# Deep stream: one output projection for two tiles, with 256 moving columns

## The chip, the cores and the metric

The kernel runs on one core of one Trainium2 chip. The metric is the device time of one execution in microseconds. Before the change it was 3288.2 us, the median of three runs (3286.59 to 3291.44).

The core has five engines that run their own instruction lists and meet through semaphores: PE (matrix multiply; its weight loads are shown apart as PEld), DVE (vector), ACT (scalar functions and evictions from PSUM), POOL (a second elementwise engine) and SP (here only a DMA queue). PE writes to PSUM, in eight banks of 128 partitions by 512 float32 values.

## The reference

The input `x` is 4 sequences of 512 tokens, 128 wide, in float32. Four blocks of cross attention and feed-forward come first; the change does not touch them. The last feed-forward, `_L3_ffn_ref`, is itself a transformer of six layers, and that is the deep stream:

```
for i in range(DEPTH):                       # 6
    x = attn_layer(shift_tokens(x), Wqkv[i], q_scale[i], k_scale[i], Wo[i]) + x
    x = ffn_layer(shift_tokens(x), ln_g[i], ln_b[i], W1[i], b1[i], W2[i], b2[i]) + x

def attn_layer(x, Wqkv, qs, ksc, Wo):        # 16 heads of 64
    q, k, v = split(x @ Wqkv)
    q = l2norm(q) * qs;  k = l2norm(k) * ksc
    q, k = rotary(q), rotary(k)
    out = local_attention(q, k, v)           # windows of 32 tokens, each sees itself and the one before
    return out @ Wo                          # 1024 -> 128
```

`out @ Wo` and the `+ x` behind it are what the change regroups. `ffn_layer` normalises, multiplies to a value and a gate of 341 each, applies gelu to the gate, and multiplies back to 128.

## The kernel before, in words

`x` stays in SBUF, transposed: 128 partitions of features, 2048 columns of tokens. A tile is 128 tokens (TT), so a layer has 16 tiles (TL) and the stream 96. The feed-forward works on blocks of four tiles, 512 tokens (BT).

All engines walk one table, `slots`. Its rows are (kind, lag, part). In turn n an engine meets each row in order and does that kind of step for tile n + lag, if the step is its own; `due` says for which tile, or that there is none. So while q and k of tile n are computed (lag 0), the scores are those of tile n - 2, the softmax those of n - 3, the projection that of n - 4, and the feed-forward belongs to the block that begins at tile n - 7, n - 8 or n - 9. Kinds that begin with f are due only where that tile number is a multiple of four. Every engine works strictly down its list: what stands behind a waiting instruction waits too.

The steps and lines around the change, in the order of a turn:

- `exp` (ACT, L1169): exponent of the centred scores; it waits for `sub` on DVE (L1247), which stands near the end of the turn before, behind `sim` (PE, L1055) and `max` (DVE, L1242).
- `qk` parts 0 to 3 (PE, L1015): a 128 x 512 matmul for q or k, alternating between banks 0 and 1. Part k needs DVE's rotary products (`uw`, L1233 and L1237) of the part two before to be done with the bank. ACT squares each (`sq`, L1154), DVE sums them (`n2`, L1208).
- `rs` (ACT, L1157 and L1159): the root for the norm, after DVE's `clamp` (L1211).
- `tr` (PE, L1022; eviction ACT, L1182): transposes of q and k. `v` (PE, L1031): the value matmuls. `pt` (PE, L1065): transposes of the probabilities. `ot` (PE, L1089): transposes of the attention's output. These four kinds share banks 2 and 3 as a ring: a use may start when ACT has evicted the use two before it (L1182, semaphore `ring_ev`).
- `wo` (PE, L1099): the projection, eight 128 x 128 weights against the eight chunks of the transposed output `oT`, summed in bank 7. A float32 matmul stands as two passes in the trace, so a tile has 16. It waits for the evicted `ot`, for bank 7 to be free of the last addition (`lblk`) and of the feed-forward's last value (`fh`), and for its weights.
- `fback` (PE, L238): transposes the normalised tokens back; it needs `fapp` (DVE, L258).
- `add` (DVE, L1266): adds bank 7 to `x`.
- `fg` (PE, L1117 gate into bank 6, L1121 value into bank 7): the value part waits for the additions that the table puts before it. `fstt` (DVE, L1280) joins gate and value. `fdown` (PE, L1129) is the down projection.
- `pv` (PE, L1078), `out` (DVE, L1259), `fin` (PE, L232), `fxf` (ACT, L1165): probabilities times values, their scaling, and the way into the feed-forward's norm.

`deep(...)` and `DEEP_PLACE` give each buffer its columns in one SBUF arena. `carry_wait` puts an instruction in front that increments a semaphore on which nothing waits.

Of the kernel before, what the change touches and what calls it, by code (L numbers as in the profile page):

```python
# [19 lines left out]
ALU = mybir.AluOpType  # L20
AX = mybir.AxisListType

SLACK = 16
D = 128
NB, BT = 4, 512
TT = 128
# [24 lines left out]
def program(nc, A, out, x_dram, cw_dram):  # L51
    ctx = ExitStack()
    with ctx:
# [14 lines left out]
        x = sb("x", [D, TOK])  # L68
# [109 lines left out]
        lotok = deep("otok")  # L178
        oT = deep("oT").rearrange("p (c n) -> p c n", c=8)
        fhid = deep("hid").rearrange("p (a n) -> p a n", a=3)  # L180
# [12 lines left out]
        def carry_wait(eng):  # L193


            eng.sem_inc(s["carried"], 1)
# [743 lines left out]
        TL = NB * NT  # L940
# [17 lines left out]
        def due(turn, kind, lag):  # L958

            tile = turn + lag  # L960
            if kind[0] == "f" and tile % SEQ:
                return None
            return tile
# [41 lines left out]
        def stream_pe(pe, L, J, kind, k):  # L1005
# [85 lines left out]
            elif kind == "wo":  # L1091
                if first:
                    pe.wait_ge(d["lo"], 16 * lay + 16)
                pe.wait_ge(s["ring_ev"], SLACK + ring_no(L, ("ot", J, 1)) + 1)
                pe.wait_ge(s["lblk"], SLACK + T)
                pe.wait_ge(s["fh"], SLACK + L * 3 * NB + wo_at[J])
                carry_wait(pe)
                for c in range(8):
                    mm = pe.matmul(ps[7][:, 0:TT], wlo[:, c * 128:(c + 1) * 128], oT[:, c, :],  # L1099
                                   start=(c == 0), stop=(c == 7))  # L1100
                mm.then_inc(s["ly"], 1)
            elif kind == "fin":
                pe.wait_ge(s["xs_ffn"], SLACK + I + 1)
                pe.wait_ge(s["fblk"], SLACK + I)
                pe.wait_ge(s["xn"], SLACK + DEEP + I)
                ln_pe_in(pe, DEEP + I, xf, 6)
            elif kind == "fback":
                ln_pe_back(pe, DEEP + I, 6)
            elif kind == "fg":
                w = DCH[k]  # L1110
                if first and k == 0:
                    pe.wait_ge(d["ffn"], 48 * lay + 48)
                pe.wait_ge(s["xn"], SLACK + DEEP + I + 1)
                if k:
                    pe.wait_ge(s["gelu"], SLACK + 3 * I + k)
                carry_wait(pe)
                pe.matmul(ps[6][0:w, :], w1[:, DI + 128 * k:DI + 128 * k + w], xnT,  # L1117
                          start=True, stop=True).then_inc(s["f_mm"], 1)
                pe.wait_ge(s["fh"], SLACK + 3 * I + k)
                pe.wait_ge(s["lblk"], SLACK + L * TL + val_at[(J, k)])  # L1120
                pe.matmul(ps[7][0:w, :], w1[:, 128 * k:128 * k + w], xnT,  # L1121
                          start=True, stop=True).then_inc(s["f_mm"], 1)
            elif kind == "fdown":
                pe.wait_ge(s["gelu"], SLACK + 3 * I + 3)
                pe.wait_ge(s["fh"], SLACK + 3 * I + 3)
                carry_wait(pe)
                for kk in range(3):
                    w = DCH[kk]
                    mm = pe.matmul(ps[6][:, :], w2[0:w, kk * D:(kk + 1) * D], fhid[0:w, kk, :],  # L1129
                                   start=(kk == 0), stop=(kk == 2))  # L1130
                mm.then_inc(s["fy"], 1)

        def stream_act(act, L, J, kind, k):
# [26 lines left out]
            elif kind == "fxf":  # L1160
                act.wait_ge(s["lblk"], SLACK + 4 * I + 4)
                act.wait_ge(s["ln_in"], SLACK + DEEP + I)
# [7 lines left out]
            elif kind in ("tr", "v", "pt", "ot"):  # L1170
# [3 lines left out]
                if kind == "v":  # L1174
                    dst, src = vo[:, 2 * t + k, :], bank[:, :]
                elif kind == "tr":
                    dst = qT[:, t % 2, four, :] if k < 2 else kT[:, four, t * TT:(t + 1) * TT]
                    src = by_four(bank[:, :])
                else:
                    dst = (ptl if kind == "pt" else oT)[:, four, :]  # L1180
                    src = by_four(bank[:, :])
# [20 lines left out]
        def stream_dve(dve, L, J, kind, k):  # L1202
# [60 lines left out]
            elif kind == "add":  # L1263
                at = J % TL * TT
                dve.wait_ge(s["ly"], SLACK + T + 1)
                dve.tensor_tensor(x[:, at:at + TT], ps[7][:, 0:TT], x[:, at:at + TT], ALU.add)\  # L1266
                   .then_inc(s["lblk"], 1)
# [35 lines left out]
        def stream_sp(sp, L, J, kind, k):  # L1303
# [24 lines left out]
            elif kind == "wo" and last:  # L1328
                sp.wait_ge(s["ly"], SLACK + T + 1)
                carry_wait(sp)  # L1330
# [133 lines left out]
        def _(pe):  # L1464
# [17 lines left out]
DEEP_PLACE = dict(kT=(0, 4096), vo=(4096, 4096), ve=(8192, 4608), qT=(12800, 2048), tabs=(14848, 6144),  # L1482
                  qks=(20992, 768), p=(21760, 2048), sq1=(23808, 512), wqkv=(24704, 3072), wlo=(27776, 1024),
                  w1=(28800, 682), w2=(29482, 384), u=(30848, 4096), w=(34944, 2048), pt=(37120, 1024),
                  otok=(38144, 1024), oT=(39168, 1024), sq0=(40192, 512), xf=(30208, 512), hid=(42244, 1536),
                  xs=(43780, 512), gelu=(44292, 1024))
# [101 lines left out]
```

## Time and profile before

| what | value |
|---|---|
| median of 3 runs | 3288.2 us |
| profiled execution | 3289.36 us |
| its span | 3287.7 us, 86965 instructions |
| PE | 3019.7 us busy, 92% |
| PEld (weight loads) | 1698.5 us, 52% |
| DVE | 2016.4 us, 61% |
| ACT | 1569.9 us, 48% |
| POOL | 1476.2 us, 45% |
| projection's group, L1099 | 1536 passes, mean 283 ns each |
| mean TensorE clock over the span | 0.964 of full |

The span is the time between the first and the last instruction that the profiler saw; the execution's own time is 1.7 us longer. A busy share is a mean over all stages, and matmuls overlap, so their mean duration is longer than the distance between their starts. The stream is the second half of the program, from about 1450 to 3265 us; the forty slices of the page show PE at 9 tenths there throughout, DVE at 7 to 8.

### The profile page before, as it was taken

How to read it: one execution, taken by the hardware profiler on the slowest of the kernel's cores; microseconds unless marked ns; L12 is line 12 of the kernel's file. 1: busy time of each engine (PE TensorE's matmuls, PEld its weight loads, DVE VectorE, ACT ScalarE, POOL GpSimd, SP SyncE). 2: the span in 40 equal slices, each digit the busy share in tenths (PEclk: the TensorE clock that was granted, in tenths of full speed). 3: DMA queues.
4: the chain of work that ended last, by engine and by line, in shares of the span. 5: the costliest groups of instructions: out<-in, count | busy, mean ns of one | idle time of the engine just before them, and what ended most of it. 6: DMA issues, size and time to landing. Idle time of an engine off the chain costs nothing. (4 is left out here: it accounts for less than half of the span.)

```text
span 3287.7 us, 86965 instructions
## 1 busy us (share of the span) xinstructions
PE 3019.7 (92%) x35892; PEld 1698.5 (52%) x35892; DVE 2016.4 (61%) x3837; ACT 1569.9 (48%) x2839; POOL 1476.2 (45%) x1249
## 2 busy tenths in 40 slices
PE   6879987799999999889999999999999999999996
PEld 3444444355444444445555555555555555555554
DVE  6742235366222222467877777787778777777783
ACT  3512234355222222445666665666666566565663
POOL 5724421122444444335555445455555545445451
PEclk9989988699999999899999999999999999999998
DMA  2023300000544444001121111111211211111111
GB/s 81 1 82 123 123 8 1 1 9 17 149 122 122 122 122 106 4 23 35 29 53 35 41 28 47 48 28 36 52 41 28 50 38 35 34 48 45 30 28 34
DMA packets 66103, 169.11 MB, mean 51 GB/s; under 512 B 14386, under 2 KB 34003, under 8 KB 56883
## 3 DMA queue, kind: packets, MB, share of 16 engines
q1 hardware_dynamic: 65714, 163.56, 19.5%
q8 instruction: 289, 4.73, 0.6%
q14 instruction: 100, 0.81, 0.1%
HBM read 110.49 MB, written 2.69 MB: 34 GB/s over the span
## 5 line engine op out<-in xcount | busy, mean ns | idle before, releaser
L1294 POOL TENSOR_TENSOR arena<-arena 128x512 f32<-128x512 f32 x384 | 487.6, 1270 | 764.4 <-DVE arena L1237 764.4
L1182 ACT ACTIVATE arena<-ps 128x512 f32<-128x512 f32 x960 | 561.2, 595 | 317.7 <-PE ps L1022 150.7
L814 POOL TENSOR_TENSOR arena<-arena 128x512 f32<-128x512 f32 x280 | 353.9, 1264 | 408.6 <-PE ps L772 275.9
L797 DVE TENSOR_TENSOR arena<-ps,arena 128x512 f32<-128x512 f32 x280 | 193.8, 692 | 537.1 <-PE ps L766 532.5
L1015 PE MATMUL ps<-arena 128*128 128x512 f32 x768 | 409.9, 616 | 31.0 <-issue 29.9
L787 ACT ACTIVATE arena<-ps 128x512 f32<-128x512 f32 x280 | 167.2, 597 | 553.3 <-PE ps L764 553.3
L1298 POOL TENSOR_TENSOR arena<-arena,rs 128x512 f32<-128x512 f32 x384 | 400.3, 1043 | 59.3 <-DVE rs L1221 59.3
L1208 DVE TENSOR_REDUCE n<-arena 128x8 f32<-128x512 f32 x384 | 256.1, 667 | 178.3 <-ACT arena L1154 178.2
L1154 ACT ACTIVATE arena<-ps 128x512 f32<-128x512 f32 x384 | 228.8, 596 | 224.8 <-PE ps L1015 224.2
L772 PE MATMUL ps<-arena 128*128 128x512 f32 x560 | 286.9, 594 | 4.5 <-POOL arena L814 4.5
L764 PE MATMUL ps<-arena 128*128 128x512 f32 x560 | 287.5, 595 | 0.0
L766 PE MATMUL ps<-arena 128*128 128x512 f32 x560 | 286.0, 592 | 0.0
L1237 DVE TENSOR_TENSOR arena<-ps,arena 128x512 f32<-128x512 f32 x384 | 261.5, 681 | 0.0
L1233 DVE TENSOR_TENSOR arena<-ps,arena 128x512 f32<-128x512 f32 x384 | 261.0, 680 | 0.0
L1022 PE MATMUL ps<-cst,arena 128*128 128x128 f32 x1536 | 245.5, 282 | 16.5 <-POOL arena L1298 16.2
L1022 PEld LDWEIGHTS ps<-cst,arena 128*128 128x128 f32 x1536 | 169.8, 141 | 162.4 <-POOL arena L1298 73.9
L228 POOL TENSOR_TENSOR rstd<-var,neghalf 128x4 f32<-128x4 f32 x56 | 57.9, 1034 | 368.2 <-DVE var L252 368.2
L1099 PEld LDWEIGHTS ps<-arena 128*128 128x128 f32 x1536 | 180.3, 193 | 76.9 <-issue 76.8
L1031 PE MATMUL ps<-arena 128*64 128x512 f32 x768 | 208.5, 621 | 3.6 <-DMA arena<-in_Wqkv 1.5
L1099 PE MATMUL ps<-arena 128*128 128x128 f32 x1536 | 198.4, 283 | 1.6 <-ACT arena L1182 0.8
L1259 DVE TENSOR_TENSOR arena<-ps,lrc 128x1024 f32<-128x1024 f32 x96 | 117.6, 1225 | 133.5 <-PE ps L1078 129.5
L1078 PEld LDWEIGHTS ps<-arena 64*32 64x32 f32 x12288 | 134.8, 105 | 105.2 <-issue 105.1
(195 smaller groups left out, 4699.6 us busy)
## 6 DMA issues: line engine op xcount, KB each, us to landing
arena<-arena SPq DMA_DIRECT2D x384, 128.0 KB, 2.5
arena<-cw_M SPq DMA_DIRECT2D x35, 768.0 KB, 5.8
arena<-cw_M SPq DMA_DIRECT2D x34, 512.0 KB, 6.0
arena<-cw_M SPq DMA_DIRECT2D x14, 1024.0 KB, 5.3
arena<-cw_M SPq DMA_DIRECT2D x43, 256.0 KB, 4.9
arena<-in_Wqkv SPq DMA_DIRECT2D x36, 256.0 KB, 3.1
arena<-in_M2gu SPq DMA_DIRECT2D x48, 128.0 KB, 2.0
arena<-in_M2dn SPq DMA_DIRECT2D x48, 64.0 KB, 2.0
```

The source lines that it names most:

```text
L764: pe.matmul(ps[4 + st % 2][:, :], wgu[:, r, 0:128], xna[:, j * BT:(j + 1) * BT], start=True, stop=True).then_inc(s["gu_mm"], 1)
L766: pe.matmul(ps[6 + st % 2][:, :], wgu[:, r, 128:256], xna[:, j * BT:(j + 1) * BT], start=True, stop=True).then_inc(s["gu_mm"], 1)
L772: pe.matmul(ps[j][:, :], wdn[:, r, :], hid[:, v % 3, :], start=False, stop=False, skip_group_check=True).then_inc(s["dn_mm"], 1)
L814: pool.tensor_tensor(hid[:, st % 3, :], gup[:, st % 2, :], cwb[m][r][:, j * BT:(j + 1) * BT], ALU.mult).then_inc(s["hid"], 1)
L1015: pe.matmul(ps[k % 2][:, :], xs[:, at:at + TT], wqkv[:, k * HALF:(k + 1) * HALF], start=True, stop=True).then_inc(s["qk_mm"], 1)
L1022: mm = pe.transpose(bank[:, c * TT:(c + 1) * TT], uu[:, 4 * (J % 2) + k, c * 128:(c + 1) * 128], ident)
L1099: mm = pe.matmul(ps[7][:, 0:TT], wlo[:, c * 128:(c + 1) * 128], oT[:, c, :], start=(c == 0), stop=(c == 7))
L1182: act.activation(dst, src, ACT.Copy).then_inc(s["ring_ev"], 1)
L1233: dve.tensor_tensor(heads(u), heads(ps[k % 2][:, :]), cos.to_broadcast([128, 8, LD]), ALU.mult)
L1237: dve.tensor_tensor(halves(w), halves(ps[k % 2][:, :])[:, :, ::-1, :], sin.rearrange("p l (a e) -> p l a e", a=2).to_broadcast([128, 8, 2, ...
L1294: pool.tensor_tensor(u, u, ww[:, k, :], ALU.add).then_inc(s["ad"], 1)
L1298: pool.tensor_tensor(heads(u), heads(u), rs[:, p, 8 * k:8 * k + 8].unsqueeze(2) .to_broadcast([128, 8, LD]), ALU.mult).then_inc(s["rope"], 1)
```

## The change

The projection and the addition are done once for a pair of tiles, at the turn of the odd one. `oT` gets a second place per chunk (`a=2`), so that the even tile's transposed output stays until the odd tile's is there, and the eight matmuls then have 256 moving columns instead of 128. The addition covers 256 columns of `x`. `due` drops `wo` and `add` for even tiles, and the semaphore counts that depend on them are halved. `oT` takes 2048 columns; `otok` moves into room whose former content is used up by then, and two buffers shift. The `carry_wait` in front of the projection goes.

```
         def due(turn, kind, lag):
             tile = turn + lag
+            if kind in ("wo", "add") and tile % 2 == 0:
+                return None
             if kind[0] == "f" and tile % SEQ:
                 return None
...
             elif kind == "wo":
-                if first:
+                if J % TL == 1:
                     pe.wait_ge(d["lo"], 16 * lay + 16)
                 pe.wait_ge(s["ring_ev"], SLACK + ring_no(L, ("ot", J, 1)) + 1)
-                pe.wait_ge(s["lblk"], SLACK + T)
-                pe.wait_ge(s["fh"], SLACK + L * 3 * NB + wo_at[J])
-                carry_wait(pe)
+                pe.wait_ge(s["lblk"], SLACK + T // 2)
+                pe.wait_ge(s["fh"], SLACK + wo_at[J])
                 for c in range(8):
-                    mm = pe.matmul(ps[7][:, 0:TT], wlo[:, c * 128:(c + 1) * 128], oT[:, c, :],
-                                   start=(c == 0), stop=(c == 7))
+                    mm = pe.matmul(ps[7][:, 0:2 * TT], wlo[:, c * 128:(c + 1) * 128],
+                                   oT[:, c, :, :].rearrange("p a n -> p (a n)"), start=(c == 0), stop=(c == 7))
...
-                pe.wait_ge(s["lblk"], SLACK + L * TL + val_at[(J, k)])
+                pe.wait_ge(s["lblk"], SLACK + val_at[(J, k)])
...
             elif kind == "fxf":
-                act.wait_ge(s["lblk"], SLACK + 4 * I + 4)
+                act.wait_ge(s["lblk"], SLACK + 2 * I + 2)
...
+                elif kind == "ot":
+                    dst, src = oT[:, four, J % 2, :], by_four(bank[:, :])
...
             elif kind == "add":
-                at = J % TL * TT
-                dve.wait_ge(s["ly"], SLACK + T + 1)
-                dve.tensor_tensor(x[:, at:at + TT], ps[7][:, 0:TT], x[:, at:at + TT], ALU.add)\
+                at = (J % TL - 1) * TT
+                dve.wait_ge(s["ly"], SLACK + T // 2 + 1)
+                dve.tensor_tensor(x[:, at:at + 2 * TT], ps[7][:, 0:2 * TT], x[:, at:at + 2 * TT], ALU.add)\
                    .then_inc(s["lblk"], 1)
...
             elif kind == "wo" and last:
-                sp.wait_ge(s["ly"], SLACK + T + 1)
+                sp.wait_ge(s["ly"], SLACK + T // 2 + 1)
```

How the instructions stand on PE, in the two kinds of turn that lose and the two that double the projection. In the changed file each line stands one or two lower (L1017 is L1015 of before, L1024 L1022, L1033 L1031, L1067 L1065, L1100 L1099, L1118 L1117, L1122 L1121, L238 the same). First PE before, from the last transposes of one turn over the projection to the third qk, the turn after the down projection's:

```order
L1022 MATMUL ps<-cst,arena 128x128 x4
L1031 MATMUL ps<-arena 64x512 x2
L1099 MATMUL ps<-arena 128x128 x8
L1065 MATMUL ps<-cst,arena 128x128 x4
L1015 MATMUL ps<-arena 128x512
L1065 MATMUL ps<-cst,arena 128x128 x4
L1078 MATMUL ps<-arena 32x64 x32
L1022 MATMUL ps<-cst,arena 128x128 x4
L1015 MATMUL ps<-arena 128x512
```

The same place on PE after the change:

```order
L1024 MATMUL ps<-cst,arena 128x128 x4
L1033 MATMUL ps<-arena 64x512 x2
L1067 MATMUL ps<-cst,arena 128x128 x4
L1017 MATMUL ps<-arena 128x512
L1067 MATMUL ps<-cst,arena 128x128 x4
L1080 MATMUL ps<-arena 32x64 x32
L1024 MATMUL ps<-cst,arena 128x128 x4
L1017 MATMUL ps<-arena 128x512
```

Between the value matmul and the transposes of the probabilities nothing stands any more. One turn later the projection is there, with 256 columns; PE after the change:

```order
L1033 MATMUL ps<-arena 64x512 x2
L1100 MATMUL ps<-arena 128x256 x8
L1067 MATMUL ps<-cst,arena 128x128 x4
L1017 MATMUL ps<-arena 128x512
L1067 MATMUL ps<-cst,arena 128x128 x4
L1080 MATMUL ps<-arena 32x64 x32
L1024 MATMUL ps<-cst,arena 128x128 x4
L1017 MATMUL ps<-arena 128x512
```

The neighbours are the same as before. In the turn of the gate and value matmuls, the third place, PE before has the projection ahead of the norm's transposition back (L238):

```order
L1031 MATMUL ps<-arena 64x512 x2
L1099 MATMUL ps<-arena 128x128 x8
L238 MATMUL ps<-cst,arena 128x128 x4
L1065 MATMUL ps<-cst,arena 128x128 x4
L1015 MATMUL ps<-arena 128x512
L1065 MATMUL ps<-cst,arena 128x128 x4
L1117 MATMUL ps<-arena 128x512
L1121 MATMUL ps<-arena 128x512
```

And after the change:

```order
L1033 MATMUL ps<-arena 64x512 x2
L238 MATMUL ps<-cst,arena 128x128 x4
L1067 MATMUL ps<-cst,arena 128x128 x4
L1017 MATMUL ps<-arena 128x512
L1067 MATMUL ps<-cst,arena 128x128 x4
L1118 MATMUL ps<-arena 128x512
L1122 MATMUL ps<-arena 128x512
```

The transposition back follows the value matmul directly, and no addition stands before the value part in this turn.

## Rows read from the trace of the kernel before

**Rows 1.** Windows: 300 us of stream. Span; PE, PEld, DVE, ACT, POOL; clock; DMA
```profile
2100.00:2400.00 300.00, 287.88 (x5266) 175.24 (x5264) 237.48 (x428) 184.51 (x342) 150.54 (x133) 1.00 0.17 39
```
**Rows 2.** Timeline, PE, turn 1. Columns: start, duration, engine, line, operation, shapes, [idle before]
```profile
2489.03 2.05 PE L1099 MATMUL ps<-arena 128*128 128x128 f32 x16
2490.92 0.60 PE L1065 MATMUL ps<-cst,arena 128*128 128x128 f32 x4
...
2494.03 2.74 PE L1129 MATMUL ps<-arena 128*128 128x512 f32 x6
...
2496.61 1.02 PE L1015 MATMUL ps<-arena 128*128 128x512 f32 x2
```
**Rows 3.** Timeline, PE and ACT, turn 2, from its first v to the next turn's
```profile
2432.34 1.08 PE L1031 MATMUL ps<-arena 128*64 128x512 f32 x4
...
2433.35 2.05 PE L1099 MATMUL ps<-arena 128*128 128x128 f32 x16
...
2434.76 0.58 ACT L1182 ACTIVATE arena<-ps 128x512 f32<-128x512 f32 x1
...
2435.49 0.63 PE L1065 MATMUL ps<-cst,arena 128*128 128x128 f32 x4
...
2448.98 1.08 PE L1031 MATMUL ps<-arena 128*64 128x512 f32 x4
```
**Rows 4.** Timeline, PE and ACT, a turn while the stream fills, without projection
```profile
1489.49 1.08 PE L1031 MATMUL ps<-arena 128*64 128x512 f32 x4
...
1492.06 0.58 ACT L1182 ACTIVATE arena<-ps 128x512 f32<-128x512 f32 x1
...
1492.78 0.63 PE L1065 MATMUL ps<-cst,arena 128*128 128x128 f32 x4 [2.21 <-ACT arena L1182]
...
1506.94 1.08 PE L1031 MATMUL ps<-arena 128*64 128x512 f32 x4
```
**Rows 5.** Windows: 3.4 us behind that wait (columns as rows 1)
```profile
1493.30:1496.70 3.40, 3.40 (x66) 1.94 (x70) 3.37 (x7) 2.00 (x4) 1.13 (x2) 0.50 0.02 5
```
**Rows 6.** Timeline, PE and DVE, turn 3, from the projection to the third qk
```profile
2449.99 2.05 PE L1099 MATMUL ps<-arena 128*128 128x128 f32 x16
...
2452.12 0.63 PE L1065 MATMUL ps<-cst,arena 128*128 128x128 f32 x4
...
2454.76 0.66 PE L1022 MATMUL ps<-cst,arena 128*128 128x128 f32 x4
2455.19 0.68 DVE L1237 TENSOR_TENSOR arena<-ps,arena 128x512 f32<-128x512 f32 x1
...
2455.97 1.10 PE L1015 MATMUL ps<-arena 128*128 128x512 f32 x2 [0.56 <-issue]
```
**Rows 7.** Timeline, PE and DVE, turn 0, from the normalisation to the third qk
```profile
2467.54 1.36 DVE L258 TENSOR_SCALAR arena<-ps,mv,rstd 128x128 f32<-128x128 f32 x4
...
2469.39 0.60 PE L238 MATMUL ps<-cst,arena 128*128 128x128 f32 x4
...
2471.56 1.02 PE L1117 MATMUL ps<-arena 128*128 128x512 f32 x2
...
2472.95 1.10 PE L1121 MATMUL ps<-arena 128*128 128x512 f32 x2 [0.37 <-DVE x L1266]
...
2473.97 0.86 PE L1078 MATMUL ps<-arena 64*32 64x64 f32 x64
...
2474.76 0.66 PE L1022 MATMUL ps<-cst,arena 128*128 128x128 f32 x4
...
2475.26 1.02 PE L1015 MATMUL ps<-arena 128*128 128x512 f32 x2
```
**Rows 8.** Timeline, PE, drain: the norm's transposition back after a wait, and its successor
```profile
3214.30 0.66 PE L238 MATMUL ps<-cst,arena 128*128 128x128 f32 x4 [0.59 <-DVE arena L258]
3214.79 1.04 PE L1065 MATMUL ps<-cst,arena 128*128 128x128 f32 x8
```
**Rows 9.** The addition's line: count, least, median, longest ns, first and last start
```profile
L1266 DVE TENSOR_TENSOR x<-ps,x x96: 227/280/292, 1513.8 to 3254.8; 128x128 f32<-128x128 f32 x96
```

More of the change, by code:

```diff
@@ L178, in program @@
         lotok = deep("otok")
-        oT = deep("oT").rearrange("p (c n) -> p c n", c=8)
+        oT = deep("oT").rearrange("p (c a n) -> p c a n", c=8, a=2)
         fhid = deep("hid").rearrange("p (a n) -> p a n", a=3)
@@ L1179, in stream_act @@
                 else:
-                    dst = (ptl if kind == "pt" else oT)[:, four, :]
+                    dst = ptl[:, four, :]
                     src = by_four(bank[:, :])
@@ L1482 @@
 DEEP_PLACE = dict(kT=(0, 4096), vo=(4096, 4096), ve=(8192, 4608), qT=(12800, 2048), tabs=(14848, 6144),
-                  qks=(20992, 768), p=(21760, 2048), sq1=(23808, 512), wqkv=(24704, 3072), wlo=(27776, 1024),
+                  qks=(20992, 768), p=(22144, 2048), sq1=(24192, 512), wqkv=(24704, 3072), wlo=(27776, 1024),
                   w1=(28800, 682), w2=(29482, 384), u=(30848, 4096), w=(34944, 2048), pt=(37120, 1024),
-                  otok=(38144, 1024), oT=(39168, 1024), sq0=(40192, 512), xf=(30208, 512), hid=(42244, 1536),
+                  otok=(21120, 1024), oT=(38144, 2048), sq0=(40192, 512), xf=(30208, 512), hid=(42244, 1536),
                   xs=(43780, 512), gelu=(44292, 1024))
```

## The prediction

> **What bounds the kernel now.** I read the busy shares by slice first, then the stream's windows, then the timeline of one block of four turns, engine beside engine. The change touches only the deep stream: six layers of 16 tiles, 96 turns, 24 blocks of four, since the feed-forward works on every fourth turn. In the stream PE is busy 287.88 of 300 us at a clock of 1.00 and DVE 237.48 [rows 1]. So PE looks like the bound everywhere. The timeline says otherwise. I number a turn by which of the four it is: turn 0 holds the feed-forward's gate and value matmuls, turn 1 its down projection, turn 3 prepares the next norm. In turns 0 and 1 PE runs nearly without a stop. In turns 2 and 3 a chain over DVE and ACT holds PE twice per turn: scores, then max and subtract on DVE, exp on ACT, the rotary's root on ACT, the eviction of the fourth transpose, and only then may PE transpose the probabilities; later PE's third qk matmul waits for DVE once more. The projection stands exactly where the first of these waits would be. So each turn is priced apart, on one block (2432 to 2507 us) whose turns repeat with the same order.
>
> **What the projection costs with 256 columns.** No row shows 256 columns. With 128, the group takes 2490.92 - 2489.03 = 1.89 us for 16 passes, 0.118 each. With 512, the down projection's six passes take 2496.61 - 2494.03 = 2.58, so 0.430 each [rows 2]. Half of a 512 pass is 0.215, which gives 16 x 0.215 = 3.44 as the low end; twice the 128 group is 3.78, the high end. On the line between 128 and 512, 256 columns take 0.118 + 0.312/3 = 0.222, and the group 3.55. I take 3.55, near the low end, because a fixed part per pass is paid once less.
>
> What a page says of this stands apart. The Trainium skill (TensorE: Matmul & The Clock Gate, Back-to-back issue gap) has weight load and matmul together set the spacing of a stream of such pairs, about 81 ns at 128 columns and 131 ns at 512. By that page I estimate a 256 column group at some 1.2 times the 128 one, 2.27 us, and the sum below would come out near 3275. The trace differs: its 512 pass costs 3.6 times its 128 pass.
>
> **Turn 1 (projection doubled).** Behind the group PE runs the transposes, qk and the down projection with no wait [rows 2]. Nothing absorbs the growth: +3.55 - 1.89 = **+1.66**. Everything queued behind it on PE, and DVE and ACT that live on PE's results, moves with it.
>
> **Turn 2 (projection gone).** Before: the first v matmul starts at 2432.34, the projection at 2433.35, the transposes of the probabilities at 2435.49, just after ACT's eviction that began at 2434.76 and took 0.58 ended at 2435.34 [rows 3]. That eviction releases the ring's bank; it stands on ACT behind the exp and the two root steps, and those behind DVE. None of that waits for the projection. Take the projection away and the transposes still start 0.15 after the eviction. The gain is **0**, and PE idles from 2433.42 (the v matmul's end) to 2435.49, 2.1 us. The trace has such a turn: when the stream fills, no tile is far enough for a projection yet. There PE waits 2.21 us for the same ACT line, and the turn, v to v, takes 1506.94 - 1489.49 = 17.45 us [rows 4] against 2448.98 - 2432.34 = 16.64 with the projection [rows 3]. So a turn without it took no less, but 0.81 more. The reason for the excess is the clock: from 1493.3 to 1496.7, right behind that wait, the granted clock was 0.50, its lower level, 1.2 GHz [rows 5]. Ends for this term: 0.15 gained (the lag behind the eviction), 0.81 lost. I count a fall in two turns of three, as its wait of 2.1 is a little shorter than the one that a fall followed: 16 x 0.81 = **13 us** in all.
>
> **Turn 3 (projection doubled).** The group now ran 2452.12 - 2449.99 = 2.13 to the transposes, eviction wait included [rows 6]. With 3.55 the transposes start 1.42 later, eviction long done. Behind them PE has a wait to give back: from the last transposes of this stretch (2454.76) to the third qk (2455.97) it takes 1.21, because DVE's second rotary product ends at 2455.19 + 0.68 [rows 6]; in turn 0 the same pair stands 2475.26 - 2474.76 = 0.50 apart [rows 7]. So 0.71 is absorbed: 1.42 - 0.71 = **+0.71**. The next wait in line is then none of DVE's: its product does not move.
>
> **Turn 0 (projection gone).** Here PE cannot simply move up by 1.89 either: next stands the norm's transposition back, which needs DVE's four normalising steps. These end at 2467.54 + 1.36 = 2468.90 [rows 7]. With 0.15 of lag it starts at 2469.05 and, coming out of a wait, takes 0.49, as in the drain, where the same instruction did wait for the same DVE line [rows 8]. That ends at 2469.54 against 2469.39 + 0.43 before: 0.28 gained. Then a real wait goes: the value matmul waited for the addition to free bank 7. Gate to value took 2472.95 - 2471.56 = 1.39; two 512 passes are 0.86, so 0.53. And the value group, out of a wait, took 1.02 to its successor instead of 0.86: 0.16 [rows 7]. Together **-0.97**; what follows in turn 0 is PE's own. Ends: 0.69 (norm's part nothing) to 2.58 (all 1.89 saved). PE stands for some 1.5 us here (from 2469.39 - 1.89, where the projection began, to 2469.05), for which I count no fall.
>
> **The rest.** The addition: 96 of 0.28 [rows 9] become 48 somewhat longer ones on DVE, at a place behind the product that PE waits for, so nothing; in turns 0 and 2 its 0.28 less falls into DVE's idle time before it meets PE's pv. The dropped increment and the halved semaphore targets: between 0 and 0.15 (a release's lag, rows 3) for each of 48; I take 0, as the group's start is in the 1.89 already. The output's transposes are evicted as before, in four runs at another stride; key transposes are already written in four such runs. The moved buffers and the reload of the projection's weights (needed a turn later than before) lie on no wait. In the drain the last projection stands on the chain: about +2.
>
> **Sum.** 1.66 + 0 + 0.71 - 0.97 = +1.40 per block, x 24 = 33.6; clock 13; drain 2: +48.6. From the profiled execution's 3289.36 (span 3287.7 and 1.7 around it): 3338. The median of the runs is 1.2 below that execution, so **3337 us**, 1.5% slower.
>
> **Rivals.**
> 1. *The weight load sets the spacing*, so a 256 column group takes no longer than a 128 one: place, the two projections of a block; price 1.89 instead of 3.55. Then turns 1 and 3 cost 0, turn 0 gives 0.97: -23, 3266, faster. It decides from a group of 2.85 downwards (0.178 a pass), where turn 1's growth is just turn 0's gain. For it: loads and matmuls do alternate. Against: 512 columns cost 3.6 times 128 [rows 2], so at 128 the load is hidden already. 8 in 100. (The page named above would put the group at 2.27, on this side.)
> 2. *PE's own work decides everywhere*: four groups of 1.89 become two of 3.55, -0.46 a block, -11, 3278. For it: PE's 96%. Against: the filling turn [rows 4]. 5 in 100.
> 3. *The slacks hide more than I see*: turn 1 pays half (0.83), turn 3 a quarter of an us, turn 0 as forecast: +0.11 a block, 3292, no change. Against: no wait in turn 1 to absorb it. 4 in 100.
> 4. *No clock falls*: 3337 - 13 = 3324. For it: the stream's clock is 1.00 now [rows 1]. Against: rows 4 and 5. 25 in 100.
> 5. *Falls in every turn 2 and half of the turns 0*: 6 more, and 12 x 1.7 (what 3.4 us at half the clock lose where no slack lies behind): 3337 + 6 + 20 = 3363. 12 in 100.
> The forecast itself holds 46 in 100.
>
> **Numbers.** Slower by over 0.2% (which is about what a measurement of this kernel tells from no change): forecast, 4 and 5, 83 in 100. Within: 4. Faster: 13. Low end: rival 4 with the 3.44 group (0.22 a block less, 5 us) and a turn 0 that gives half as much again (0.5 a block, 12 us), some 3307; I go to 3300. High end: rival 5 and a part of the 3.78 group, 3368. What is left out is the faster and the unchanged cases and a little above.
>
> **What would show it.** Right: the projection's group is 3.4 to 3.7 long; PE stands about 2 us ahead of the probabilities' transposes in turn 2, released by ACT; the wait of the third qk is gone from turn 3 but stays in turn 2; no value matmul waits for the addition; falls of the clock inside the stream, just behind turn 2's waits; a block longer by 1.4 us or more. Wrong: transposes that start right behind v in turn 2, a group under 2.9, or a block shorter than before.

## The result, and the profile after

The changed kernel takes 3340.3 us, the median of four runs (3338.37 to 3343.85). The kernel before, run beside it, takes 3287.9 us (median of four). The ratio is 1.0159, with a 95% interval of 1.0143 to 1.0175, so the change costs 52 us. The forecast was 3337, in a range of 3300 to 3368.

First the page of the changed kernel: span and busy shares.

```profile
span 3342.2 us, 85243 instructions
PE 3013.1 (90%) x35124; PEld 1681.7 (50%) x35124; DVE 2015.9 (60%) x3789; ACT 1571.0 (47%) x2839; POOL 1476.8 (44%) x1249
```

PE is busy 6.6 us less than before (3019.7) in a span that is 54.5 us longer: work went, and idle time took its place. The window of the stream that answers to [rows 1], same columns:

```profile
2100.00:2400.00 300.00, 279.03 (x5113) 167.44 (x5110) 230.24 (x406) 178.37 (x330) 147.28 (x131) 0.99 0.17 39
```

Every engine does about 3% less per 300 us, and the clock is 0.99 where it was 1.00.

Where the 54.5 us arise can be read from the down projections (L1129, now L1130), of which there is one per block. The first starts at 1607.4 instead of 1602.9, 4.5 later. Of this 1.8 is there before the stream's first qk (1455.8 instead of 1454.0), in a part of the program that the change leaves alone; the filling of the stream itself costs 2.7. From the first to the 22nd, 21 blocks, it takes 1601.6 instead of 1561.8: the stream costs 39.8. From the 22nd to the end it takes 133.2 instead of 123.0: the drain costs 10.2.

Inside the stream, the four turns from value matmul to value matmul, in us. "Undisturbed" is what a turn takes in most blocks that have neither a fall of the clock nor a break (a stop of PE inside a group of small matmuls, see below); the means are over 20 blocks.

| turn | before, undisturbed | after, undisturbed | difference | forecast | before, mean | after, mean | difference |
|---|---|---|---|---|---|---|---|
| 1 (projection doubled) | 18.14 | 19.81 | +1.67 | +1.66 | 18.17 | 19.92 | +1.75 |
| 2 (projection gone) | 16.62 | 16.62 | 0 | 0 (and 0.54 for the clock) | 16.86 | 16.97 | +0.11 |
| 3 (projection doubled) | 17.52 | 18.12 | +0.60 | +0.71 | 17.74 | 18.76 | +1.02 |
| 0 (projection gone) | 21.54 | 20.55 | -0.99 | -0.97 | 21.63 | 20.67 | -0.96 |
| block | 73.82 | 75.10 | +1.28 | +1.40 (1.94) | 74.39 | 76.32 | +1.93 |

Now the block of four turns that answers to [rows 2, 3, 6, 7], PE alone: start, duration, line, operation, shapes, and in brackets the idle time before it and what ended it. Turn 1, with the doubled projection:

```profile
2476.41 3.72 PE L1100 MATMUL ps<-arena 128*128 128x256 f32 x16
2479.97 0.60 PE L1067 MATMUL ps<-cst,arena 128*128 128x128 f32 x4
2480.41 1.02 PE L1017 MATMUL ps<-arena 128*128 128x512 f32 x2
```

The group takes 2479.97 - 2476.41 = 3.56 us and nothing waits behind it. Turn 2 of the block, without a projection:

```profile
2458.47 1.08 PE L1033 MATMUL ps<-arena 128*64 128x512 f32 x4
2461.66 0.63 PE L1067 MATMUL ps<-cst,arena 128*128 128x128 f32 x4 [2.11 <-ACT arena L1185]
...
2464.30 0.66 PE L1024 MATMUL ps<-cst,arena 128*128 128x128 f32 x4
2465.51 1.10 PE L1017 MATMUL ps<-arena 128*128 128x512 f32 x2 [0.55 <-issue]
```

From the value matmul to the transposes of the probabilities it takes 2461.66 - 2458.47 = 3.19 us. It was 3.15 with the projection between them [rows 3]. PE waits for ACT's eviction, and the whole gap is where 1.89 us of work stood. The wait ahead of the third qk (0.55) is still there, while in turn 3 it is gone:

```profile
2482.59 0.66 PE L1024 MATMUL ps<-cst,arena 128*128 128x128 f32 x4
2483.08 1.02 PE L1017 MATMUL ps<-arena 128*128 128x512 f32 x2
```

That pair stands 0.49 apart, where it was 1.21 [rows 6]. Turn 0, of the block before:

```profile
2420.01 0.66 PE L238 MATMUL ps<-cst,arena 128*128 128x128 f32 x4 [1.38 <-DVE arena L258]
2422.23 1.02 PE L1118 MATMUL ps<-arena 128*128 128x512 f32 x2
2423.09 1.02 PE L1122 MATMUL ps<-arena 128*128 128x512 f32 x2
2424.04 0.86 PE L1080 MATMUL ps<-arena 64*32 64x64 f32 x64
```

Gate to value is 0.86 instead of 1.39, so the wait for the addition is gone [rows 7], and PE waits for DVE's normalisation instead. PE's waits over the stream, in total us, times, and the longest:

```profile
PE ps L1067 <- ACT arena L1185: 47.7, 23, 2.1
PE ps L238 <- DVE arena L258: 29.7, 20, 2.1
PE ps L1024 <- POOL arena L1301: 9.8, 18, 0.6
...
PE ps L1017 <- issue: 8.3, 15, 0.6
PE ps L1033 <- DMA arena<-in_Wqkv: 5.6, 5, 2.4
```

The first two lines are the two places that lost the projection. Together PE stands there for 77 us. Before, the first had 4 waits of together 0.7 us and the second none; the largest was that of PE's third qk, 46 waits of together 25.9 us, and it has shrunk to 15 of 8.3. The last line is the v matmul's wait for the next layer's weights, at the five borders between layers; it was 4 waits of 1.5 us.

The clock does fall, but not as often as forecast. One block in windows (columns as rows 1): first the 3.4 us just behind turn 2's wait, then the 3.2 us across the wait, then 3.2 us behind the first stretch:

```profile
2386.30:2389.70 3.40, 3.40 (x74) 2.66 (x73) 3.37 (x7) 1.24 (x3) 1.29 (x2) 0.52 0.02 5
2383.00:2386.20 3.20, 1.17 (x6) 0.83 (x7) 2.58 (x7) 2.94 (x7) 1.75 (x2) 0.99 0.00 0
2389.80:2393.00 3.20, 3.18 (x74) 1.31 (x72) 2.28 (x4) 1.73 (x3) 3.20 (x4) 1.00 0.00 0
```

In the first stretch the granted clock is 0.52, so nearly all of it at the lower level, 1.2 GHz, as while the stream filled [rows 5]; around it the clock is 0.99 and 1.00. In the 21 blocks there are seven such falls behind turn 2's wait, and two in turn 0. The five turns 2 with a fall and nothing else take 17.23 to 17.46, against 16.62 without: 0.72 more on the mean. Two more blocks, of 78.6 and 79.2 us, have the fall in turn 0: one behind a wait of 2.03 for the normalisation, the other behind a wait of 2.36 for the next layer's weights, which the forecast did not count.

One thing the forecast did not know of: breaks. PE stops inside one of the 64-record groups of `pv` or `sim`, where no instruction waits for a semaphore. The page's word for it is issue:

```profile
2455.22 0.76 PE L1057 MATMUL ps<-arena 64*32 64x64 f32 x52
2456.32 0.33 PE L1057 MATMUL ps<-arena 64*32 64x64 f32 x12 [0.34 <-issue]
```

There are 24 of them in the stream after, together 13.95 us from last start to next start, and 16 of 8.25 us before. All 46 of the two whole traces from 1600 us on (27 and 19) end 2.2 to 3.2 us after the start of a transfer on the instruction queue, which brings 16 KB at a time. Of all moments of the stream only some 14 in 100 have such a start 2.2 to 3.2 us ahead of them. For the break above, from the view of DMA, the 0.3 us that hold the transfer's start (kind: packets, MB, share of 16 engines):

```profile
q8 instruction: 1, 0.02, 20.0%
```

In the drain, last, PE's chain before and after. Before:

```profile
3246.29 1.50 PE L1078 MATMUL ps<-arena 64*32 64x64 f32 x128 [0.34 <-ACT arena L1182]
3251.10 3.65 PE L1099 MATMUL ps<-arena 128*128 128x128 f32 x16 [0.83 <-ACT arena L1182]
```

After:

```profile
3294.77 1.99 PE L1080 MATMUL ps<-arena 64*32 64x64 f32 x122 [0.15 <-ACT arena L1185]
3298.66 0.43 PE L1080 MATMUL ps<-arena 64*32 64x64 f32 x6 [1.90 <-issue]
3300.50 1.97 PE L1091 MATMUL ps<-cst,arena 128*128 128x128 f32 x8 [1.41 <-DVE arena L1262]
3303.15 5.98 PE L1100 MATMUL ps<-arena 128*128 128x256 f32 x16 [0.69 <-ACT arena L1185]
```

The last projection runs at the lower clock for most of its length in both kernels and costs 5.98 - 3.65 = 2.33 more. A break of 1.90 stands ahead of it, and the transposes of the output run at the lower clock too. The clock over the last two blocks, before and after:

```profile
3164.70:3232.90 68.20, 62.83 (x1288) 40.84 (x1286) 48.41 (x85) 39.10 (x69) 30.41 (x28) 1.00 0.11 25
3232.90:3272.60 39.70, 26.05 (x414) 16.34 (x405) 12.53 (x25) 11.07 (x15) 1.02 (x1) 0.83 0.01 2
```

```profile
3209.00:3281.40 72.40, 64.56 (x1256) 41.88 (x1254) 48.39 (x83) 39.38 (x69) 28.99 (x26) 0.95 0.11 24
3281.40:3327.00 45.60, 28.05 (x396) 16.97 (x389) 12.51 (x24) 11.29 (x15) 1.02 (x1) 0.74 0.01 1
```

### The profile page after: what moved, and what is told of

Same layout as the page of the kernel before. It is cut to its first block, busy times and chain, and to the rows that moved or that the text cites. A ratio compares the mean times of both kernels' runs of the same rounds, so it can differ in the third digit from the quotient of the medians.

```text
span 3342.2 us, 85243 instructions
## 1 busy us (share of the span) xinstructions
PE 3013.1 (90%) x35124; PEld 1681.7 (50%) x35124; DVE 2015.9 (60%) x3789; ACT 1571.0 (47%) x2839; POOL 1476.8 (44%) x1249
## 4 chain that ended last, share of the span: by engine, by line
PE 58%; DVE 6%; issue 5%; ACT 4%; POOL 1%; DMA 0%; SPq 0%; DVEq 0%; POOLq 0%; ACTq 0%
PE ps L1017 9%; PE ps L764 5%; PE ps L766 5%; PE ps L772 5%; PE ps L1100 5%; PE ps L1080 4%; PE ps L1033 4%; PE ps L1057 4%; PE ps L1024 3%; PE ps L1067 3%; PE ps L1091 2%; PE ps L1118 2%; PE ps L1130 2%; ACT arena L1185 2%; DVE lmx L1245 2%
## 5 line engine op out<-in xcount | busy, mean ns | idle before, releaser
L1017 PE MATMUL ps<-arena 128*128 128x512 f32 x768 | 413.8, 621 | 12.5 <-issue 11.5
L1024 PE MATMUL ps<-cst,arena 128*128 128x128 f32 x1536 | 247.4, 284 | 14.3 <-POOL arena L1301 14.2
L1024 PEld LDWEIGHTS ps<-cst,arena 128*128 128x128 f32 x1536 | 171.4, 142 | 161.4 <-issue 97.6
L1033 PE MATMUL ps<-arena 128*64 128x512 f32 x768 | 209.6, 621 | 7.6 <-DMA arena<-in_Wqkv 5.6
L660 POOL TENSOR_TENSOR arena<-arena,rc 128x616 f32<-128x616 f32 x96 | 116.5, 1215 | 159.4 <-DVE rc L623 159.4
L1100 PE MATMUL ps<-arena 128*128 128x256 f32 x768 | 180.8, 389 | 1.3 <-ACT arena L1185 0.7
```

Of the source, the lines that this page charges most:

```text
L1017: pe.matmul(ps[k % 2][:, :], xs[:, at:at + TT], wqkv[:, k * HALF:(k + 1) * HALF], start=True, stop=True).then_inc(s["qk_mm"], 1)
L1024: mm = pe.transpose(bank[:, c * TT:(c + 1) * TT], uu[:, 4 * (J % 2) + k, c * 128:(c + 1) * 128], ident)
L1033: mm = pe.matmul(bank[64 * par:64 * par + 64, :], xs[:, at + 64 * k:at + 64 * k + 64], wqkv[:, (4 + par) * HALF:(5 + par) * HALF], start=T ...
L1100: mm = pe.matmul(ps[7][:, 0:2 * TT], wlo[:, c * 128:(c + 1) * 128], oT[:, c, :, :].rearrange("p a n -> p (a n)"), start=(c == 0), stop=(c ...
```

## The experiments

The theory throughout is the prediction's: each turn has its own price, turn 2 gives nothing back since ACT and DVE hold PE there, and a long wait of PE can be followed by a fall of the clock. Ten kernels were run. Times are medians, each against the kernel before on the same chip (3287 to 3288 us). The counts of falls and breaks are those of the profiled execution.

### One pair at a time

Only tiles 0 and 1 share a projection, tiles 2 and 3 keep their own:

```
+        PAIRS, PLACE_OF = {1: [0, 1], 2: [2], 3: [3]}, {0: 0, 1: 1, 2: 0, 3: 0}
...
-            if kind in ("wo", "add") and tile % 2 == 0:
+            if kind in ("wo", "add") and tile % SEQ not in PAIRS:
```

> Only tiles 0 and 1 of each block share a projection; tiles 2 and 3 have their own, as in the kernel before. Turn by turn: turn 0 gives back about 0.97 us, turn 1 loses 1.67 (a 256 column group of 3.56 for 1.89), turns 2 and 3 stay as before, so +0.7 a block, +17 us over 24 blocks, plus up to 5 for falls of the clock behind turn 0's wait: 3305 to 3310. PE's own work: one start and sixteen short passes less per block, about 0.2 us, so 3283. If the falls of the clock behind turn 2's wait made the loss, none is left here and the time is that of the kernel before, 3288.

Measured: 3309.2 us, ratio 1.0063 (1.0047 to 1.0079), so +21.8. Turn 1 is 19.80 undisturbed, turn 0 20.55, turns 2 and 3 as before. Turn 2's wait is gone from PE's waits but for one of 0.2 us, and no clock falls behind it; one does in turn 0, behind a wait of 1.90 for the normalisation. Then the other pair alone:

```
+        PAIRS, PLACE_OF = {0: [0], 1: [1], 3: [2, 3]}, {0: 0, 1: 0, 2: 0, 3: 1}
```

> Only tiles 2 and 3 share a projection; tiles 0 and 1 have their own. Turn by turn: turn 2 gives nothing and idles 2.1 us, turn 3 loses 0.6 to 1.0, turns 0 and 1 stay; 24 blocks make 14 to 25, and the last projection at the end of the program some 5 more: 3303 to 3318. With the pair 0 and 1 alone it should add up to the whole change's +52. PE's own work: 3283. Falls of the clock as the main cause: nearly the whole loss here, 3330 to 3340.

Measured: 3318.0 us, 1.0097 (1.0080 to 1.0114), +30.7. Turn 2 waits again, 23 times and 47.7 us in all, five falls of the clock stand behind it, and turn 3 goes from 17.51 to 18.12 undisturbed. The two halves add up to +52.5; the whole change is +52.4. Both kernels have the moved buffers and the dropped increment of the whole change, and the turns that keep their own projections take what they took before, so neither has a price of its own. So the price can be told by pair, and the larger part is the pair whose even tile gave up a place that cost nothing.

### Work put back where the projection stood

The changed kernel with eight more 128-column matmuls in turn 2, whose product nobody uses, at the projection's old place:

```
+            elif kind == "fill":
+                pe.wait_ge(s["lblk"], SLACK + fill_at[J][0])
+                pe.wait_ge(s["fh"], SLACK + fill_at[J][1])
+                for c in range(8):
+                    pe.matmul(ps[7][:, 0:TT], wlo[:, c * 128:(c + 1) * 128], ident,
+                              start=(c == 0), stop=(c == 7))
```

> The changed kernel with eight extra 128 column matmuls (16 passes, their result unused) in turn 2, exactly where the projection stood before. Turn by turn: PE waits there for ACT's eviction anyway, so 24 x 1.89 = 45 us of added PE work cost nothing; the falls of the clock behind that wait go, and the time is 3330 to 3341. PE's own work: 3340 + 45 = 3385. If the extra work only half fits, some 3360.

Measured: 3334.8 us, 1.0145 (1.0130 to 1.0160). 24 groups of 1.89, 45 us of work on the engine that is busy 90%, made the kernel 5.5 us faster than the changed one. The timeline of turn 2 in this kernel (L1043 is the value matmul, L1117 the added group, L1077 the transposes of the probabilities):

```profile
2455.22 1.08 PE L1043 MATMUL ps<-arena 128*64 128x512 f32 x4
2456.23 2.05 PE L1117 MATMUL ps<-cst,arena 128*128 128x128 f32 x16
2458.37 0.63 PE L1077 MATMUL ps<-cst,arena 128*128 128x128 f32 x4
```

2458.37 - 2455.22 = 3.15: the distance of the kernel before, of the changed kernel within 0.04, and of this one. That is the term "turn 2: 0" by itself. And no clock falls behind turn 2 any more, where the changed kernel has seven. Its 21 blocks take 1594.6 us instead of 1601.6; of these 7.0 the smaller sum of breaks (12.34) makes 1.6, which leaves some 5 us for the seven falls.

The same in turn 0, where the wait for the normalisation is (there with the identity as weights):

```
-        FILL = (2,)
+        FILL = (0,)
```

> The changed kernel with eight extra 128 column matmuls (16 passes, result unused) in turn 0, where the projection stood, and no addition. Turn by turn: the passes fit into the 1.5 us wait for the normalisation but for 0.28, so +7 us, and the two falls of the clock behind that wait (2.7 each) go: 3340 + 7 - 5 = 3342; an undisturbed turn 0 of 20.83 instead of 20.55. If the gain of 0.97 in turn 0 was PE's freed time: 24 x 0.97 = 23 lost, 3363, and the turn is back at 21.54.

Measured: 3345.2 us, 1.0176 (1.0161 to 1.0192), 4.9 more than the changed kernel for 45 us of work. Turn 0 goes from 20.55 to 20.93 undisturbed (20.83 was expected), and its two falls are gone, while ten stand behind turn 2. Only one of these two had followed the wait that the added work fills; the other had followed the wait for the weights, which at that place is 0.69 long here instead of 2.36. The rivals by which PE's own work counts, 3385 with turn 2 filled and 3363 with turn 0, are both out.

Over all kernels, the falls behind turn 2's wait go with that wait: seven after the change, five with tiles 2 and 3 paired, ten in the last run, five with the two halves of the next, nine in the run with 32 added matmuls at the end of this section, and none in the kernel before, with tiles 0 and 1 paired or with turn 2 filled.

### Two halves instead of 256 columns

The pair's projection as two groups of 128 columns, in the turn of the odd tile:

```
-                for c in range(8):
-                    mm = pe.matmul(ps[7][:, 0:2 * TT], wlo[:, c * 128:(c + 1) * 128],
-                                   oT[:, c, :, :].rearrange("p a n -> p (a n)"), start=(c == 0), stop=(c == 7))
+                for a in range(2):
+                    for c in range(8):
+                        mm = pe.matmul(ps[7][:, a * TT:(a + 1) * TT], wlo[:, c * 128:(c + 1) * 128], oT[:, c, a, :],
+                                       start=(c == 0), stop=(c == 7))
```

> The changed kernel with the pair's projection as two halves of 128 columns, 32 short passes instead of 16 of 256, at the same place. Turn by turn: a group of 2 x 1.79 + 0.10 = 3.68 instead of 3.56, so 0.12 longer in turns 1 and 3, +6 us: 3346; the regrouping, not the width, makes the loss. If every start of an accumulation cost what a whole group's start costs: 3.78, +11, 3351. If the 256 columns themselves were what slows PE: back towards 3290.

Measured: 3336.3 us, 1.0150 (1.0134 to 1.0165). The time is a miss: 3346 was expected, and the kernel is no slower than with 256 columns (4 us less by the medians). The prices are not: turn 1 is 19.92 undisturbed and turn 3 18.23, each 0.11 above the changed kernel's where 0.12 was worked out, so 256 columns do save that little. The saving drowns in the rest: 14 breaks of 8.11 us instead of 24 of 13.95, and a drain of 128.7 instead of 133.2. Differences of a few us between two such programs can't be read from the price of one group.

### The one gain alone

The kernel before, with tile 0's addition earlier on DVE, so that it frees bank 7 before the value matmul needs it:

```
-            ("v", 0, 0), ("sum", -3, 0), ("wo", -4, 0), ("n2", 0, 0), ("uw", 0, 0), ("fback", -8, 0), ("pt", -3, 0),
+            ("v", 0, 0), ("sum", -3, 0), ("wo", -4, 0), ("add0", -4, 0), ("n2", 0, 0), ("uw", 0, 0), ("fback", -8, 0), ("pt", -3, 0),
...
+            if kind in ("add", "add0") and (kind == "add0") != (tile % SEQ == 0):
+                return None
```

> The kernel before, with one edit: DVE's addition for tile 0 of each block stands ahead of the norm sum and the rotary products instead of behind them, so that bank 7 is free before the value matmul asks for it. Turn by turn: turn 0 loses its wait between gate and value (0.53) and the cold start behind it (0.16), 0.69 x 24 = 16 us: 3271. If the gain of turn 0 in the change came from the missing projection itself (PE work or the norm's transposition), nothing here: 3287. If DVE is the bound in turn 0, moving 0.28 us ahead of the product costs up to 0.28 x 24 = 7: 3294.

Measured: 3272.9 us, 0.9959 (0.9946 to 0.9971): 15.5 us faster than the kernel before. Turn 0 of this kernel:

```profile
2458.84 2.05 PE L1101 MATMUL ps<-arena 128*128 128x128 f32 x16
2460.73 0.60 PE L238 MATMUL ps<-cst,arena 128*128 128x128 f32 x4
...
2462.90 1.02 PE L1119 MATMUL ps<-arena 128*128 128x512 f32 x2
2463.76 1.02 PE L1123 MATMUL ps<-arena 128*128 128x512 f32 x2
2464.71 0.86 PE L1080 MATMUL ps<-arena 64*32 64x64 f32 x64
```

Gate to value 0.86, value to `pv` 0.95, where the kernel before has 1.39 and 1.02 [rows 7]. The turn takes 20.93 instead of 21.54: 0.61. Of the 0.99 that the change gained in turn 0, this much needs neither another place nor another width of the projection; it is a wait for an addition that stood too late in a list.

### A pair in the turn that has room

If turn 2 has 2.1 us of room and turn 1 none, the pair belongs the other way round: tiles 1 and 2 together in turn 2, tiles 0 and 3 alone.

```
+        PAIRS, PLACE_OF = {0: [0], 2: [1, 2], 3: [3]}, {0: 0, 1: 0, 2: 1, 3: 0}
```

> Another pairing: tiles 1 and 2 of a block share a projection of 256 columns in turn 2; tiles 0 and 3 keep their own. Turn by turn: turn 1 loses its projection and then waits for ACT's eviction from 1.0 to 1.9 us behind v, so it gains 1.0 of 1.89; turn 2's group takes 3.56, of which 2.13 fill the old place and 0.8 the later wait, so it loses 0.6; -0.4 x 24 = -10: 3278. PE's own work: -0.2 x 24, 3283. If a pair costs wherever it stands, as in the two other pairings: 3305.

Measured: 3290.0 us, 1.0007 (0.9998 to 1.0015, 12 runs): no gain. It is a miss, as 3278 was expected. Turn 1 gives 0.98 (17.16 undisturbed) and turn 2 takes 0.61 (17.23), both as expected. But a wait for ACT takes part of turn 1's place (24 waits of together 18.4 us), 24 breaks of 12.06 us come instead of 16 of 8.25 and lie mostly in turn 2, whose mean is 17.68, and the drain is 4.8 longer. PE's waits of this kernel, then of the next, in which ACT's exponent and root stand behind the eviction that turn 1 waits for:

```profile
PE ps L1072 <- ACT arena L1192: 18.4, 24, 0.8
```

```
-            ("exp", -3, 0), ("qk", 0, 0), ("rs", -1, 0), ("tr", -2, 3), ("sq", 0, 0), ("newton", -1, 0), ("mul", -1, 0),
+            ("qk", 0, 0), ("tr", -2, 3), ("exp", -3, 0), ("rs", -1, 0), ("sq", 0, 0), ("newton", -1, 0), ("mul", -1, 0),
```

> The same pairing, and on ACT the exp and the root stand behind the eviction of the fourth transpose instead of ahead of it. Turn by turn: the probabilities' transposes then wait for the exp alone; in turn 1 that frees 0.3 us more, in turns 2 and 3 nothing, since DVE's product holds the third qk there: -0.7 x 24 = -17, 3271. If the eviction was not what held the transposes: 3278 as without it. If the later exp delays DVE's sum and with it the product: 0.6 a turn in turns 2 and 3, +29: 3305.

```profile
PE ps L1072 <- ACT arena L1177: 10.2, 22, 0.5
```

Measured: 3282.5 us, 0.9983 (0.9975 to 0.9991). Turn 1 drops from 17.16 to 16.95, so ACT's order did hold it, but the gain is 5.9 us, a third of the 17 that were expected, mostly for the same two reasons: 19 breaks of 10.02 us and a drain of 129.3. Last, the early addition on top of it:

```
-            ("v", 0, 0), ("sum", -3, 0), ("wo", -4, 0), ("n2", 0, 0), ("uw", 0, 0), ("fback", -8, 0), ("pt", -3, 0),
+            ("v", 0, 0), ("sum", -3, 0), ("wo", -4, 0), ("add0", -4, 0), ("n2", 0, 0), ("uw", 0, 0), ("fback", -8, 0), ("pt", -3, 0),
```

> Both gains in one kernel: tiles 1 and 2 share a projection in turn 2, tiles 0 and 3 keep their own, ACT's exp and root stand behind the fourth transpose's eviction, and tile 0's addition stands ahead of the norm's sums on DVE, as in the run that moved this addition alone (15.5 us off the kernel before). The two edits touch different turns. Theory (prices per turn add up): p12x at 3282.5 less 24 blocks x 0.65 to 0.70 us = 3266 to 3267; T0 at 20.9 to 21.0 instead of 21.5, the value matmul waits no more for the addition, the other turns as in p12x (17.0, 17.65, 17.64), no fall of the clock in T0. Rival: the turns do not add up, the breaks inside the small matmuls or a fall of the clock take it back: 3273 or more, no better than the early addition alone.

Measured: 3270.9 us, 0.9950 (0.9938 to 0.9963). Turn 0 falls to 20.94, as by the theory, but the sum is between theory (3266 to 3267) and rival (3273 or more). Its stream, the same 21 blocks, takes 1540.4 us, 6.8 less than with the early addition alone (1547.2); its drain takes 128.7 instead of 124.8. The two versions' intervals overlap. Both beat the kernel before and the changed one; the early addition does it with one row of a table and its condition.

### Where the breaks come from

The changed kernel with 32 unused matmuls put once, at the third tile of the stream. Behind them the program is the same, only later in PE's list:

```
+            if kind == "fill" and tile != 2:
+                return None
```

> The changed kernel with 32 matmuls of 128 columns put once, at the third tile of the stream; everything behind them is the same list, only it stands that many instructions later in PE's program. It tells what the breaks inside the groups of small matmuls hang on. Theory (they come where PE's next piece of program is still on its way, so they go by the place in the program): the steady work is that of the changed kernel (T1 least 19.8, T3 least 18.1), but the breaks fall into other blocks: at most a third of them in the same block and turn as in the changed kernel, each again ending 2.2 to 3.2 us behind the start of an instruction transfer; the time 3340 + 5 (32 x 2 x 0.118 = 7.6 us of matmuls, some of it in a wait), give or take 8 for another lot of breaks: 3335 to 3353. Rival (they go by the engines' work, a place where PE runs dry): they stay in the same blocks and turns, 24 of about 14 us in all, and the time is 3343 to 3348.

Measured: 3340.1 us, 1.0154 (1.0138 to 1.0169). The undisturbed turns stay (19.81, 16.62, 18.12, 20.56), and there are 21 breaks of 12.20 us. Of the 26 breaks that the changed kernel has from its first down projection to the drain, not one comes back in the same block and place (within 1.3 us). 13 of 25 come back exactly two blocks earlier, but that tells little, as just as many come back five blocks earlier and inside the changed kernel 13 breaks have a like one three blocks on. Each break again ends 2.3 to 3.2 us after the start of a transfer of instructions. So what the engines do in a block does not fix the breaks, and the rival is out.

The other traces say how far the place in the program does. The three kernels with tiles 1 and 2 paired run the same list on PE and differ on ACT and DVE alone. Of the breaks of the second 16 of 19, and of those of the third 17 of 21, lie at the same block and place as one of the first (24). With the changed kernel, whose list differs, the first shares 4 of its 24. But the kernel before and the one with the early addition also run one list on PE, and share only 6 of 16. So the place in the program has a part in it and does not decide alone. That PE had no instruction to issue in the breaks is the reading that fits; no row shows PE's instruction buffer itself.

## Why the prediction came out close, and which of its steps did not

The time lies 3 us above the forecast, but partly by luck, because misses cancel.

**The projection's price** was taken as 3.55; it is 3.56, and with it the first rival, which needs 2.85 or less, falls. The Trainium skill (TensorE: Matmul & The Clock Gate, Back-to-back issue gap) would have made the group 2.27 by the estimate in the prediction. The trace disagrees here as it did for 128 and 512 columns. The sum of 3275 that the prediction gives with that estimate leaves out the 13 us for the clock.

**Turn 1** (+1.66) and **turn 0** (-0.97) are the undisturbed turns' +1.67 and -0.99. In turn 0 the parts are less exact than their sum. The early addition alone gives 0.61, where the prediction had 0.53 for the wait and 0.16 for its aftermath: value to `pv` falls from 1.02 to 0.95 and not to 0.86. The reversed test, work put back into turn 0, cost 0.38, where the prediction had 0.28 for the earlier transposition.

**Turn 2** (0 for PE's work) is shown three ways: the distance of 3.15 to 3.19 with projection, without, and with unused work in its place. That is also why the second rival, PE's own work everywhere at 3278, fails though PE looked like the bound.

**Turn 3** was mis-sized, 0.60 for 0.71. The wait of the third qk gave back 1.21 - 0.49 = 0.72, as forecast. What the forecast left out is that wait's aftermath, which it did count in turn 0. The `pv` groups behind the third qk of [rows 6] and of the changed kernel's turn 3 above:

```profile
2457.00 0.86 PE L1078 MATMUL ps<-arena 64*32 64x64 f32 x64
```

```profile
2484.03 0.86 PE L1080 MATMUL ps<-arena 64*32 64x64 f32 x64
```

Out of the wait the qk took 2457.00 - 2455.97 = 1.03 to its successor; without it 2484.03 - 2483.08 = 0.95. Counted from the turn's first v matmul, PE is 0.69 later at the third qk and 0.61 later at `pv` and from there on. One more wait stands near the turn's end, which the prediction did not look at: PE's last transposes wait for POOL. The row of before in the block of [rows 6], and one of an undisturbed turn 3 after:

```profile
2465.90 0.66 PE L1022 MATMUL ps<-cst,arena 128*128 128x128 f32 x4 [0.63 <-POOL arena L1298]
```

```profile
2112.82 0.65 PE L1024 MATMUL ps<-cst,arena 128*128 128x128 f32 x4 [0.62 <-POOL arena L1301]
```

It is as long in both kernels, so it gave nothing back: POOL's product comes later by as much as PE does. The mean grows by +1.02, since more breaks lie in the turn.

**The clock** was mis-sized, not misplaced. It falls behind turn 2's waits, as rows 4 and 5 suggested, but in seven of 21 blocks and not in two of three, at 0.72 each instead of 0.81: some 5 us in place of 11.4 for these blocks. The waits are all about as long (2.06 to 2.07 where a fall followed, 2.06 to 2.13 in the other fourteen); what picks them was not found.

**The drain** was mis-sized: 10.2, where its 2 and the forecast price of two blocks make 5.9. The last projection takes 2.33 of it, near the 2, and a break takes 1.90, which the forecast did not have; the rest goes with a lower clock (0.95 and 0.74 in the two stretches, where it was 1.00 and 0.83) and was not split further. That part of the drain runs at the lower clock could have been read from the kernel before, where the last group takes 3.65 instead of 2.05. **The filling** had only the price of one block, 1.9, and costs 2.7.

**Breaks** had no step at all. The forecast for 21 blocks was 29.4 for the price and 11.4 for the clock, together 40.8; measured are 39.8, made of other parts. The undisturbed difference of 1.28 gives 26.9, and seven falls at 0.72 give 5.0. The larger sum of breaks is 5.7. What is left, 2.2, stands beside the two falls in turn 0, for which the prediction had counted none, and the longer waits for the next layer's weights (5.6 us instead of 1.5), which the prediction did not look at. This splitting is worked out from one profiled execution of each kernel and was not tested term by term.

So the stream came out at the forecast because breaks took the place of falls, which is luck. The ends of the stream, forecast at 7.8 and measured at 12.9, and the 1.8 us from ahead of the stream are what the forecast lacks.

Two of the prediction's rivals were priced too low: 3266 (the first) and 3292 (the third) leave out the 13 us for the clock, though turn 2's wait is the same in them. With it they stand at 3279 and 3305; the group of 3.56 and turn 1's +1.67 decide against them all the same.

## What to carry to other kernels

Merging two groups of 128 columns saved 0.11 us a pair here; what decided was where the work stood. In this kernel a group that stood in a wait cost nothing, and moved to a full stretch (turn 1) it cost all of itself: look for the distance between its neighbours, not for PE's share. Look for what stands too late in a list first; one addition moved ahead of the norm's sums and the rotary products gained 15.5 us, more than any regrouping alone. And price the fill and the drain by their own rows, as the clock there is another.

## What the runs showed of the hardware

In the changed kernel's turn 2 the granted clock fell behind waits of 2.06 to 2.07 us in seven blocks and not behind waits of 2.06 to 2.13 in fourteen, each time for some 3.4 us, whereas unused matmuls in the wait took the falls of that turn away. It fell in the same way behind waits for DVE (2.03) and for a weight transfer (2.36).

In the changed kernel PE stops for 0.2 to 1.1 us in the stream (2.2 in the drain, from start to start) inside dense groups of small matmuls, each stop ending 2.2 to 3.2 us after an instruction transfer of 16 KB begins. Which groups are hit goes partly by the place in the program: a kernel with 32 more matmuls at one place has other blocks hit (none of 26 in common), and kernels with one PE list share 16 of 19 and 17 of 21 in two cases and 6 of 16 in a third. Between the kernels run here the sum of the breaks in the stream lay between 4.13 and 13.95 us: a gain of that size between two programs is no proof of a mechanism.
